# Three-product second layer for two more experts, weight casts moved from ScalarE to GpSimd, and VectorE's splits placed between the first gatings

## The edit

Units 4 to 7 (the first half's third and fourth expert, chunks 16 to 23) get the three-product second layer that units 12 to 27 have, with the double ReLU on ScalarE and the split on VectorE. All seven casts to w2h go from ScalarE to GpSimd, in a new order that begins with experts 2 and 3. VectorE's four new splits stand between the gatings of slots 0 and 1, and before and after `turned_stats(2)`; its `second_low(2)` and `second_low(3)` come earlier than they did.

```diff
-SECOND = (1, 5, 2, 3, 6, 7, 4)
+SECOND = (2, 3, 1, 5, 6, 7, 4)
-FIRST_SPLIT = 12
-LAST_SPLIT = 28
+SPLIT_UNITS = (4, 5, 6, 7) + tuple(range(12, 28))
...
 def split_unit(u):
-    return FIRST_SPLIT <= u < LAST_SPLIT
+    return u in SPLIT_UNITS
 def splits_until(u):
-    return min(max(u - FIRST_SPLIT + 1, 0), LAST_SPLIT - FIRST_SPLIT)
+    return len([v for v in SPLIT_UNITS if v <= u])
...
# GpSimd
+            def second_high(e):
+                pool.wait_ge((ld_first if e < 2 else ld_rest)[1], 16)
+                if e >= NW:
+                    pool.wait_ge(hid_used, SLOT_END[LAST_USE[e - NW]])
+                V.tensor_copy(w2h[e % NW][:], w2raw[:, e, :]).then_inc(w2_hi, 1)
...
             inverse_root(n3, 2, 4)
+            for e in SECOND[0:2]:
+                second_high(e)
             inverse_root(n1, 4, 8)
             inverse_root(n2, 4, 8)
             add_out(0)
             inverse_root(n3, 4, 8)
             for s in range(1, 4):
                 add_out(s)
+                if s < 3:
+                    second_high(SECOND[s + 1])
             pick_adapters()
             for s in range(4, LAST_SUMMED):
                 if s != LAST_OF_FIRST:
                     add_out(s)
+                if s == 5:
+                    second_high(SECOND[4])
+                if s == 6:
+                    for e in SECOND[5:7]:
+                        second_high(e)
...
# ScalarE
-            def second_high(e):
-                act.wait_ge((ld_first if e < 2 else ld_rest)[1], 16)
-                if e >= NW:
-                    act.wait_ge(hid_used, SLOT_END[LAST_USE[e - NW]])
-                A_(w2h[e % NW][:], w2raw[:, e, :], ACT.Copy).then_inc(w2_hi, 1)
...
                 if u == 8:
                     styled(2)
-                    second_high(1)
                 if u == 10:
                     gate_exp(1)
-                    second_high(5)
                 if u == 11:
-                    second_high(2)
                     turned_gates(1)
...
-                if u == 13:
-                    second_high(3)
                 if u == 14:
                     first_high(6)
-                    second_high(6)
                 if u == 16:
                     first_high(7)
-                    second_high(7)
                     adapter_rows(0)
-                if u == 17:
-                    second_high(4)
...
# VectorE
             first_low(4)
+            second_low(2)
             dve.wait_ge(inv_ready, q2)
             V.scalar_tensor_tensor(nmr[:, gs[1]], n2.mv[:, gs[1], 0], -1.0, n2.inv[:, gs[1]],
                                    ALU.mult, ALU.mult).then_inc(nmr_ready, 1)
+            split_hidden(4)
             gate_out(0)
+            split_hidden(5)
             gate_out(1)
+            second_low(3)
+            split_hidden(6)
             q2 = turned_stats(2)
+            split_hidden(7)
             style_factors(2, q2)
             gate_out(2)
             split_styled(2)
...
             V.memset(gT[A:A + 1, :], 1.0).then_inc(gT_one, 1)
-            second_low(2)
             gate_out(4)
-            for u in range(FIRST_SPLIT, LAST_SPLIT):
+            for u in SPLIT_UNITS[4:]:
                 split_hidden(u)
...
                 if u == 14:
                     rotation_rows()
-                    second_low(3)
```

## The computation

```python
h = h_norm * gamma[:, None, :] + beta[:, None, :]
h_flat = h.reshape(-1, D)                                   # 1024 x 128
probs = jax.nn.softmax(h_flat @ router_w, axis=-1)
gates, idx = jax.lax.top_k(probs, TOPK)                     # TOPK = 2
...
hid = jax.nn.relu(jnp.einsum('nd,edf->nef', h_flat, exp_w1) + exp_b1)   # 8 experts, 512 wide
eout = jnp.einsum('nef,efd->ned', hid, exp_w2) + exp_b2
y = jnp.einsum('ned,ne->nd', eout, combine)
return x + y.reshape(x.shape)
```

## The kernel as it stood

| what | value |
|---|---|
| time, median of 3 runs | 147.35 us (147.01 to 149.24) |
| profiled execution: time / span | 147.18 us / 145.4 us |
| granted TensorE clock, mean | 0.996 |
| PE busy | 136.1 us (94%) |
| ACT busy / DVE busy / POOL busy | 96.6 us (66%) / 92.8 us (64%) / 26.0 us (18%) |
| ACT's fp32r ReLU (L600), x32 | 22.2 us, 693 ns of one |
| DVE's split of a unit (L948), x12 at 128x1024 from w2m | 14.7 us, 1223 ns of one |
| the chain that ended last, by engine | PE 65%; issue 10%; DVE 8%; ACT 7%; DMA 4%; POOL 3% |

### Profiler output for the unedited kernel

How to read it: one execution, slowest core, us unless ns; L and a number is a source line. 1 busy time by engine, 2 the same in 40 slices (tenths; PEclk the granted TensorE clock), 3 DMA queues, 4 the chain that set the end, 5 groups by cost and what they waited for, 6 DMA issues and landing times.

```text
span 145.4 us, 2194 instructions
## 1 busy us (share of the span) xinstructions
PE 136.1 (94%) x674; PEld 104.5 (72%) x674; DVE 92.8 (64%) x313; ACT 96.6 (66%) x180; POOL 26.0 (18%) x40
## 2 busy tenths in 40 slices
PE   7699999999999999999999979999999999999950
PEld 7567856989988656476567858888888588997540
DVE  0097886975897207369877994782755715871673
ACT  4271698973738905957799997999989753555010
POOL 4001230210023205012256020220220002500110
PEclk9999999999999999999999999999999999999998
DMA  3999950000005800440764469926145102360011
GB/s 108 179 372 440 433 240 0 0 0 0 5 5 211 207 17 0 74 72 5 162 206 77 71 193 271 297 47 135 46 104 105 36 0 55 77 163 0 0 36 36
DMA packets 7195, 16.30 MB, mean 112 GB/s; under 512 B 968, under 2 KB 2176, under 8 KB 6800
## 3 DMA queue, kind: packets, MB, share of 16 engines
q1 hardware_dynamic: 4960, 12.40, 24.8%
q0 software_dynamic: 1936, 3.43, 14.8%
q10 hardware_dynamic: 288, 0.34, 0.7%
HBM read 12.18 MB, written 0.57 MB: 88 GB/s over the span
## 4 chain that ended last, share of the span: by engine, by line
PE 65%; issue 10%; DVE 8%; ACT 7%; DMA 4%; POOL 3%; DVEq 0%; ACTq 0%; POOLq 0%
PE bank L1264 12%; PE bank L1238 8%; PE bank L1242 8%; PE bank L1239 8%; PE bank L1255 5%; PE bank L1257 5%; PE bank L1256 5%; DMA intb<-ints 4%; POOL n_inv L473 2%; PE bank L1137 2%; PE bank L1268 2%; PE bank L1276 2%; ACT L522 2%; PE bank L1283 2%; PE bank L1219 1%
## 5 line engine op out<-in xcount | busy, mean ns | idle before, releaser
L596 ACT ACTIVATE w2m<-bank,wsm 128x512 f32<-128x512 f32 (+1 forms) x60 | 35.2, 609 | 11.1 <-PE bank L1242 10.4
L1238 PE MATMUL bank<-hsh,w1h 128*128 128x512 f32 (+1 forms) x80 | 35.1, 438 | 0.3 <-DVE hsh L855 0.3
L1242 PE MATMUL bank<-hsl,w1h 128*128 128x512 f32 (+1 forms) x80 | 28.0, 350 | 0.0
L1239 PE MATMUL bank<-hsh,w1l 128*128 128x512 f32 (+1 forms) x80 | 27.9, 349 | 0.0
L1264 PE MATMUL bank<-w2m,w2raw 128*128 128x256 f32 (+1 forms) x72 | 24.3, 451 | 0.0
L948 DVE TENSOR_TENSOR hidl<-w2m,hidh 128x1024 fp32r<-128x1024 f32 x12 | 14.7, 1223 | 14.9 <-ACT hidh L600 14.9
L600 ACT ACTIVATE hidh<-bank,wsm 128x512 fp32r<-128x512 f32 x32 | 22.2, 693 | 0.0
L473 POOL TENSOR_TENSOR n_inv<-n_v,expo 128x2 f32<-128x2 f32 (+1 forms) x12 | 10.1, 841 | 60.7 <-DVE n_v L779 60.7
L1238 PEld LDWEIGHTS bank<-hsh,w1h 128*128 128x128 f32 x80 | 15.1, 188 | 6.4 <-issue 3.4
L1239 PEld LDWEIGHTS bank<-hsh,w1l 128*128 128x128 f32 x80 | 15.1, 189 | 4.2 <-issue 2.4
L1242 PEld LDWEIGHTS bank<-hsl,w1h 128*128 128x128 f32 x80 | 15.0, 188 | 2.5 <-DVE hsl L857 0.4
(11 more groups left out here) (164 smaller groups left out, 210.6 us busy)
## 6 DMA issues: line engine op xcount, KB each, us to landing
xb<-gates_all SPq DMA_DIRECT2D x7, 256.0 KB, 3.7
cg<-gates_all SPq DMA_DIRECT2D x7, 256.0 KB, 3.7
branch<-z POOLq DMA_DIRECT2D x7, 256.0 KB, 3.9
w1raw<-w SPq DMA_DIRECT2D x1, 1536.0 KB, 11.0
w2raw<-w SPq DMA_DIRECT2D x1, 1536.0 KB, 14.5
branch<-x POOLq DMA_DIRECT2D x6, 256.0 KB, 3.9
rot<-rot_all SPq DMA_DIRECT2D x1, 1536.0 KB, 7.5
w1raw<-w SPq DMA_DIRECT2D x1, 512.0 KB, 7.8
```

The lines of the kernel that those rows point to most:

```text
L596: ins = A_(chunk(hid, n), src, ACT.Relu, bias=b)
L1238: M(o, w1h[w][:, cs], high, start=True, stop=False)
L1239: M(o, w1l[w][:, cs], high, start=False, stop=False)
L1242: M(o, w1h[w][:, cs], low, start=False, stop=True).then_inc(hid_mm, 1)
```

## On the chip

New time over old: 1.0108, so slower.

The changed kernel takes 150.22 us in the median (148.19 to 154.49, 20 runs), the kernel before 147.62 us in the median of 20 runs taken with it (146.73 to 149.24). Nine of the changed kernel's 20 executions were in a slower state, four of them at 152.4 to 154.5 us with a mean granted clock of 0.97 instead of 0.99; over the others and the undisturbed ones of the kernel before the ratio is 1.0108, 95% interval 1.0071 to 1.0145: about 1.1% slower, where no change that matters was forecast and the range ended at 149.0 us. The profiled execution took 148.38 us with a span of 146.5 us, 1.1 us more than before; what follows explains these 1.1 us.

The account below looks back on a forecast made before the run. TensorE, busy for 94% of the span, was taken as the bound. 147.35 + 0.7 (longer chain to chunk 28) - 0.5 (shorter adapter wait) = 147.5 us; 147.4 us was predicted, range 145.9 to 149.0 us, 8 times in 10.

Parts of the forecast that it names:

- The step that failed: GpSimd's casts of second-layer weights: 18% busy, it delivers each several microseconds before VectorE asks; even 2 us casts would fit.
- the sum, 147.35 + 0.7 - 0.5 us: Whole kernel: time before, plus the later chain to chunk 28, less the shorter adapter-row wait: 147.5 us.
- its rival ("or slow VectorE"): GpSimd's casts take several microseconds or slow VectorE, part of the way to 150.5 us; slower by over 2%: chance 0.07.
- The split on the chain: VectorE's 1.22 us split of unit 7 ahead of the style factors, where 0.57 us was idle: +0.65 us.
- The saved products: TensorE, eight changed chunks: 1.2 us less work, little reaching the end because chunk 28 waits for the styled tokens' cast.
- The wait for the adapter rows: TensorE's 0.75 us wait at 86.00 us shrinks as the weight cast ahead of the rows leaves ScalarE: -0.5 us.
- The norm on ScalarE 3 us later, without harm: Eight more ReLUs delay the second half's norm about 3 us, to just about when TensorE reaches its transposes.
- Everything behind the adapters in step: After 90 us nothing moves except in step.
- The strongest rival: Slow casts plus doubled ReLUs holding hidden banks and norm: chain to chunk 28 3 us later, 150.5 us; chance 0.07.

## Review

### Why the prediction was wrong

The span of the profiled execution grew by 1.1 us, from 145.4 to 146.5 us, and its cause is the chain of steps from VectorE's style factors of the second half to the hidden layer of chunk 28, for which TensorE waits. Two things make it longer. GpSimd's cast of expert 1's second-layer weights shut VectorE out in the middle of it: 0.83 us. The new work on the splits costs the rest: 0.76 us. Counted from the four 128x512 products near 23 us, up to which all kernels do the same, chunk 28 starts 1.59 us later than before (38.27 against 36.68 us). About 0.5 us comes back at 87 us, where TensorE waits less for ScalarE's adapter rows.

**The step that failed: "GpSimd is 18% busy and gets each cast several microseconds before VectorE asks for it, so even casts of 2 us would fit."** That the casts are in time is right: the one of expert 1 took 0.90 us, the longest of the seven 1.98 us, and VectorE never waited for one. What failed is that their cost on VectorE was put at nothing. A cast can cost VectorE time without VectorE waiting for its output: dev_g, a 128x4 product that took 0.16 us before, took 0.99 us and ended with the cast, 58.96 against 58.94 us. With this one cast moved behind GpSimd's second add, dev_g took 0.15 us and chunk 28 started 0.83 us earlier. Without any new split the same cast lengthened two other steps of the chain, mulT to 0.53 us and addT to 0.77 us, and put chunk 28 out by 0.97 us; with the cast moved there too, both took 0.16 us and chunk 28 stood where it was before, within 0.02 us. So the sum, 147.35 + 0.7 - 0.5 us, lacked a term of +0.8 to +1.0 us. The prediction named it only as a part of its rival ("or slow VectorE"), among bigger things, and gave that little weight.

The Trainium skill, page "GPSIMD Engine Reference", section "Key points", says that GpSimd "shares its SBUF interfaces with VectorE", with contention for VectorE's instructions that have two SBUF inputs or run in a two-port mode. The traces agree in part: dev_g, mulT and addT each read two SBUF tensors, and all three grew beside the cast. But tmpT between them reads two as well and took its usual 0.15 us inside the record of the cast, so having two inputs did not lengthen every step.

**How much of the measured time this explains.** The sum comes to 147.55 us (147.4 us was forecast); the missing term takes it to about 148.4 us, near the profiled execution (148.38 us) and still inside the range that ended at 149.0 us. The median of 20 executions is 150.22 us, 2.6 us above the kernel before. The ratio of 1.0108 is 1.6 us, of which the profile shows 1.1 us. Executions of the changed kernel spread from 148.19 to 154.49 us; no trace here shows what lengthens the long ones, so that part of the miss stays open.

**The trace of the kernel before had it the other way round.** GpSimd's small copies for the adapters, 33x33, take 0.20 us by themselves. The timelines of POOL and DVE before the change:

```profile
73.34 0.21 POOL L492 COPY adapt_one<-wsm 33x33 f32 x1 [0.48 <-issue]
...
75.73 1.26 POOL L492 COPY adapt_one<-wsm 33x33 f32 x1 [0.83 <-issue]
```

```profile
75.70 1.23 DVE L948 TENSOR_TENSOR hidl<-w2m,hidh 128x1024 fp32r<-128x1024 f32 x1 [1.07 <-ACT hidh L600]
```

The copy at 75.73 us takes 1.26 us, six times as long, and ends 0.06 us after VectorE's split, which began 0.03 us ahead of it. This row could have raised the question where each of the seven new casts will meet a VectorE operation with two inputs; the cast behind the first add comes at 58 us, in the middle of the style factors.

**The split on the chain: right, a little small.** The forecast was that the split of unit 7 (chunks 22 and 23), 1.22 us long, stands ahead of the style factors where 0.57 us of idle time was, for +0.65 us. Measured: 1.14 us from its start to the next step, less 0.53 us, so +0.61 us, and 0.16 us more from the transposes, which started later although TensorE had less to do. With the casts back on ScalarE, so that only the splits were new, chunk 28 was 0.77 us late. Removing unit 7's split with no cast in the way gave back 0.45 us; the 0.16 us that are missing from 0.61 us are a delay of addT that isn't explained.

**The saved products: right that they don't arrive.** TensorE's work on the eight changed chunks was forecast to shrink by 1.2 us, 0.15 us a round; a round measured 1.39 us against 1.55 us before. It ended in waits ahead of chunk 28: 0.19 and 0.18 us for doubled ReLUs, 0.86 us for the low part of unit 7, and a longer wait for hsh (1.10 against 0.31 us), the cast of the styled tokens that chunk 28 reads. TensorE has to reach chunk 28 in order, and what lets it start is made elsewhere. With the splits alone the rest of the span was 0.84 us longer than before (123.02 against 122.18 us).

**The wait for the adapter rows: right.** 0.5 us was forecast; the wait fell from 0.75 to 0.15 us, and from chunk 28 to the second adapter products the distance shrank by 1.59 - 1.07 = 0.52 us. With the casts on GpSimd and no other change, and expert 1's cast out of the way, this is what remains: 0.39 us less from the four products near 23 us to the end.

**The norm on ScalarE 3 us later, without harm: right but for 0.16 us.** It started at 51.24 instead of 48.32 us, and was done before TensorE reached the transposes. These started 0.24 us later, 0.16 us of it added behind the four products near 23 us.

**Everything behind the adapters in step: right.** From the second adapter products to the end it is 59.35 us, against 59.40 us before.

The strongest rival, that the doubled ReLUs ahead of the norm hold the chain, is left with little: with units 4 to 6 doubled, unit 7 not, and the cast out of the way, chunk 28 was 0.31 us late, 0.16 us of it the unexplained delay of addT, against 1.59 us in the changed kernel.

### What to carry to other kernels

Before moving work to GpSimd, list VectorE's operations with two SBUF inputs that lie on a chain which TensorE waits for, and place the new work where none of them runs: 0.90 us of cast cost 0.83 to 0.98 us in the wrong place, and nothing measurable 4 us later. An idle engine isn't a free one when its work can hold a busy one, as the casts on GpSimd held VectorE here; look for operations in the old trace that take several times their usual length, and see what the other engine did then. Work saved ahead of a wait is worth nothing until the chain behind that wait is shorter, and anything added to an engine of that chain counted here in full, less its own idle time there.

### What the runs showed of the hardware that was not expected

The shutting out goes both ways, and it acts in three more places of the changed kernel. At 32 us two casts ran beside VectorE's products of weights and mask (w2m) and the first half's dev_g: these took 1.44 and 0.56 us, against 1.02 and 0.15 us before, 0.83 us together, and nothing waited for them: the first-layer product at 43.3 us starts 20.01 us behind the four products near 23 us in both kernels. At 79.7 us a split took 2.42 us where 1.23 us is usual. At 87.5 us it was GpSimd that lost: one cast took 1.98 us, and the two there 2.53 us, while VectorE's steps kept their lengths. The rows, timelines of POOL and DVE:

```profile
32.27 1.68 POOL L490 CAST w2h<-w2raw 128x512 fp32r<-128x512 f32 x2
...
80.09 0.92 POOL L490 CAST w2h<-w2raw 128x512 fp32r<-128x512 f32 x1
...
87.48 2.53 POOL L490 CAST w2h<-w2raw 128x512 fp32r<-128x512 f32 x2
```

```profile
33.40 0.56 DVE L839 TENSOR_TENSOR dev_g<-dev_h,style_g 128x2 f32<-128x2 f32 x1
...
79.68 2.42 DVE L947 TENSOR_TENSOR hidl<-w2m,hidh 128x1024 fp32r<-128x1024 f32 x1 [0.42 <-ACT hidh L608]
```

The long split costs nothing: TensorE has no idle row between 61.57 and 87.15 us. It began 0.41 us ahead of the cast, grew by 1.19 us, more than the cast's 0.92 us, and ended 1.09 us behind it, while the cast wasn't lengthened. So the loss isn't simply that the later one waits for the end of the earlier one; what decides it wasn't tested.

The start of the program varies. The first eight 128x256 products of the first layer took 1.96 us in the changed kernel's profile and 3.75 us in that of the kernel with the cast moved, 2.37 and 3.24 us in two others. The line's own view gives the time of one product at the start, min/median/max in ns, for these two kernels:

```profile
L1132 PE MATMUL bank<-xf,wl x12: 379/379/483, 5.3 to 8.9; 128*128 128x256 f32 x12
```

```profile
L1133 PE MATMUL bank<-xf,wl x8: 634/634/763, 5.3 to 8.4; 128*128 128x256 f32 x8
```

The granted clock of the stretch reads 1.00 in both. Between these two the four 128x512 products near 23 us shift by 1.6 us (24.90 against 23.30 us), as much as the largest effect studied here. Whether this is also what spreads the executions of one kernel (the kernel before took 146.97 to 149.51 us in 31 of them) can't be said, as each was profiled once, and what sets it was not tested.
